# Message products two groups ahead, alternated tile by tile with the products of destination sums, in a graph layer

**Trace summary.** One profiled execution on the slowest core, in us unless ns is written; L12 is line 12 of the kernel. 1 busy time (PEld: TensorE's weight loads), 2 busy tenths in 40 slices (PEclk: granted clock), 3 DMA queues, 4 the chain that ended last, 5 costly groups with the idle time before them and its releaser, 6 DMA issues.

```text
span 989.9 us, 21860 instructions
## 1 busy us (share of the span) xinstructions
PE 773.9 (78%) x4750; PEld 622.5 (63%) x4822; DVE 662.5 (67%) x1590; ACT 380.2 (38%) x648; POOL 717.1 (72%) x762
## 2 busy tenths in 40 slices
PE   1744695666438888888878888989999899899998
PEld 1714472222138777777777777777777778777784
DVE  7667868788835555555577775666767766766665
ACT  2743597666413333333344443222222222222230
POOL 6777777777777777777777777777777777777730
PEclk9856798556559999999999999999999999999999
DMA  9476523333543333333444433333333323332313
GB/s 294 119 269 179 132 72 75 81 80 80 131 104 74 72 73 73 76 73 72 91 102 92 100 72 83 66 64 77 64 66 75 67 64 76 64 66 64 67 42 98
DMA packets 102661, 91.31 MB, mean 92 GB/s; under 512 B 73637, under 2 KB 78389, under 8 KB 102408
## 3 DMA queue, kind: packets, MB, share of 16 engines
q1 hardware_dynamic: 76144, 51.04, 19.6%
q0 software_dynamic: 24256, 37.31, 17.6%
q10 hardware_dynamic: 2136, 1.62, 0.6%
HBM read 72.00 MB, written 14.54 MB: 87 GB/s over the span
## 4 chain that ended last, share of the span: by engine, by line
SPq 29%; PE 29%; issue 13%; DVE 11%; ACTq 7%; ACT 5%; DMA 4%; DVEq 1%
SPq L596 15%; PE pd L989 9%; PE pb L1001 7%; ACTq L823 5%; PE pc L978 4%; DVE ring L1332 4%; SPq L538 4%; SPq L589 4%; PE pc L876 3%; SPq L524 2%; ACTq L413 2%; SPq L580 2%; DMA big_a<-zeros 2%; PE pa L918 1%; DMA xs<-x_stack 1%
## 5 line engine op out<-in xcount | busy, mean ns | idle before, releaser
L642 POOL DMA_INDIRECT ring<-p_table,src_idx x710 | 671.2, 945 | 216.5 <-issue 194.9
L989 PE MATMUL pd<-hm 128*97 128x193 f32 x1564 | 292.8, 329 | 0.0
L978 PEld LDWEIGHTS pc<-w3q,r_sb 128*128 128x128 f32 x1564 | 201.4, 194 | 101.8 <-issue 50.2
L978 PE MATMUL pc<-w3q,r_sb 128*128 128x96 f32 x1564 | 210.1, 278 | 64.5 <-issue 30.7
L989 PEld LDWEIGHTS pd<-hm 128*97 128x97 f32 x1564 | 246.0, 166 | 3.4
L799 ACT ACTIVATE r_sb<-pa 128x512 f32<-128x512 f32 x196 | 116.7, 596 | 274.2 <-issue 173.3
L1285 DVE TENSOR_TENSOR gram<-gram,pd 97x97 f32<-97x97 f32 x196 | 50.2, 256 | 174.6 <-PE pd L989 166.6
L809 ACT ACTIVATE hm<-pc 128x384 f32<-128x384 f32 x196 | 96.1, 490 | 181.6 <-DVE pc L1279 173.2
L1182 DVE BATCH_NORM_STATS2 edge_st<-r_sb 96x512 f32 (+1 forms) x196 | 121.5, 675 | 35.6 <-ACT r_sb L761 34.2
L1279 DVE TENSOR_TENSOR pc<-pc,ring 128x384 f32<-128x384 f32 x194 | 108.4, 559 | 43.2 <-PE pc L978 42.8
L1001 PE MATMUL pb<-ring 128*128 128x288 bf16 x784 | 112.4, 287 | 21.7 <-DVE ring L1332 21.7
(11 more groups left out here) (125 smaller groups left out, 477.9 us busy)
## 6 DMA issues: line engine op xcount, KB each, us to landing
w3q<-q_table SPq DMA_DIRECT2D x782, 11.2 KB
ring<-p_table,src_idx POOLq DMA_INDIRECT x710
ln_buf<-p_table ACTq DMA_DIRECT2D x704, 0.4 KB
xs<-x_stack SPq DMA_DIRECT2D x98, 72.0 KB
x_stack<-ring SPq DMA_DIRECT2D x6, 980.0 KB, 5.6
xs<-x_stack SPq DMA_DIRECT2D x98, 60.0 KB
ln_buf<-p_table SPq DMA_DIRECT2D x320, 0.4 KB
ring<-in_x_nodes SPq DMA_DIRECT2D x5, 480.0 KB, 10.8
```

The costliest lines, as they stand in the source:

```text
L642: nc.gpsimd.indirect_dma_start(out=ring[:, tile * C:(tile + 1) * C], out_offset=None, in_=table, in_offset=bass.IndirectOffsetOnAxis(ap=id ...
L978: last = nc.tensor.matmul(pc[:, j % 2, t * C:(t + 1) * C], r_sb[:, j % 2, t * TILE:(t + 1) * TILE], w3q[:, j, t, :], start=True, stop=True)
L989: last = nc.tensor.matmul(pd[0:M1, j % 2, 0:HW], hm[:, j, t, WIN:HW], hm[:, j, t, :], start=(t == 0), stop=(t == n - 1))
```

**Starting point.**

| what | value |
|---|---|
| time, median of 3 runs | 986.55 us (986.41 to 986.78) |
| span of the profiled execution | 989.9 us |
| busy: TensorE, VectorE, ScalarE, GpSimd | 773.9, 662.5, 380.2, 717.1 us |
| `gram` additions (one per group), 300 to 500 us | 67 |
| `gram` additions, 500 to 600 us | 32 |
| `gram` additions, each 100 us from 600 to 900 us | 24 |
| GpSimd's gathers of line 642 from `p_table` | 710, 945 ns each, 216.5 us idle before them in all |
| TensorE's products of line 978 waiting for the edges' relu, 330 to 980 us | 25.2 us, 28 times |
| last addition of source rows (group 195) | at 967.81 us |

**Computes.**

```python
def mlp(h, W, b, gamma, beta):              # normalised over all rows
    h = relu(h @ W + b)
    return gamma * (h - mean(h, 0)) * rsqrt(var(h, 0) + EPS) + beta

h = relu(layernorm(x))                       # (6250, 96)
node = mlp(h, W_node, ...)
edge = mlp(edge_attr, W_edge, ...)           # (100000, 4) -> (100000, 96)
msg = mlp(concat([h[src], h[dst], edge]), W_msg, ...)
out = x + segment_sum(msg, dst) + node
```

**Patch.** TensorE now makes the edge features three groups ahead (before: two) and the message products two groups ahead (before: one). The four message products of group g+2 alternate, tile by tile, with the four products of destination sums of group g, after the waits of both. The one-hot products that gather `NEAR` rows stand after `edges` and ahead of those waits; before, they stood between the message products and the destination sums. ScalarE's relu of the edges is one group further ahead. VectorE adds source rows to group g+1 first, then takes in the sums of group g-1, then builds the one-hot rows of group g+2; before it built these rows first and took in the sums of group g last. The work itself is the same.

```diff
@@ -812,6 +812,7 @@
 
                 keep_edges(0, 0)
                 keep_edges(0, 1)
+                keep_edges(0, 2)
                 keep_messages(0, 0)
 
                 def load_far(n):
@@ -826,7 +827,7 @@
                 far_nodes = None
                 act.wait_ge(src_in, 16)
                 for g in range(NG):
-                    keep_edges(0, g + 2)
+                    keep_edges(0, g + 3)
                     keep_messages(0, g + 1)
                     for n in far_part(g, 0, FAR_BY_ACT * FAR_T, 2):
                         load_far(n)
@@ -965,7 +966,7 @@
                                      xs[:, g // 2 % 4, j % 2 * GROUP:j % 2 * GROUP + n * TILE],
                                      start=True, stop=True).then_inc(edge_lin, 1)
 
-                def products(i, j):
+                def products_ready(i, j):
 
                     i, j = at(i, j)
                     if not exists(i, j):
@@ -974,21 +975,34 @@
                     pe.wait_ge(edge_relu, g + 1)
                     pe.wait_ge(q_in[j], i * (16 * TPG) + 16 * n)
                     wait(pe, msg_relu, g - 1)
-                    for t in range(n):
-                        last = nc.tensor.matmul(pc[:, j % 2, t * C:(t + 1) * C], r_sb[:, j % 2, t * TILE:(t + 1) * TILE],
-                                                w3q[:, j, t, :], start=True, stop=True)
-                    last.then_inc(pre_summed, 1)
-
-                def window_sum(i, j):
-
-                    g, n = num(i, j), tiles(i, j)
+
+                def product(i, j, t):
+
+                    i, j = at(i, j)
+                    if not exists(i, j) or t >= tiles(i, j):
+                        return
+                    g = num(i, j)
+                    last = nc.tensor.matmul(pc[:, j % 2, t * C:(t + 1) * C], r_sb[:, j % 2, t * TILE:(t + 1) * TILE],
+                                            w3q[:, j, t, :], start=True, stop=True)
+                    if t == tiles(i, j) - 1:
+                        last.then_inc(pre_summed, 1)
+
+                def window_ready(i, j):
+
+                    g = num(i, j)
                     pe.wait_ge(msg_relu, g + 1)
                     wait(pe, win_added, g - 1)
                     pe.wait_ge(hot_built, g + 1)
-                    for t in range(n):
-                        last = nc.tensor.matmul(pd[0:M1, j % 2, 0:HW], hm[:, j, t, WIN:HW], hm[:, j, t, :],
-                                                start=(t == 0), stop=(t == n - 1))
-                    last.then_inc(win_summed, 1)
+
+                def window_part(i, j, t):
+
+                    g, n = num(i, j), tiles(i, j)
+                    if t >= n:
+                        return
+                    last = nc.tensor.matmul(pd[0:M1, j % 2, 0:HW], hm[:, j, t, WIN:HW], hm[:, j, t, :],
+                                            start=(t == 0), stop=(t == n - 1))
+                    if t == n - 1:
+                        last.then_inc(win_summed, 1)
 
                 def gather_near(n):
 
@@ -1005,18 +1019,26 @@
 
                 edges(0, 0)
                 edges(0, 1)
-                products(0, 0)
+                for g in range(2):
+                    products_ready(0, g)
+                    for t in range(TPG):
+                        product(0, g, t)
+                    if g == 0:
+                        edges(0, 2)
 
                 def fast(i):
                     for j in range(BODY):
-                        edges(i, j + 2)
-                        products(i, j + 1)
+                        edges(i, j + 3)
                         if isinstance(i, int) and num(i, j) >= NG - 2:
 
                             keep_clock(W_GATHER[num(i, j) - (NG - 2)])
                         for n in near_turns(num(i, j)):
                             gather_near(n)
-                        window_sum(i, j)
+                        products_ready(i, j + 2)
+                        window_ready(i, j)
+                        for t in range(TPG):
+                            product(i, j + 2, t)
+                            window_part(i, j, t)
                 for i in range(LOOPS):
                     fast(i)
             with pe.Else():
@@ -1278,8 +1300,9 @@
                         rows = ring[:, slot(g) * (TPG * C):slot(g) * (TPG * C) + n]
                     V.tensor_tensor(pc[:, j % 2, 0:n], pc[:, j % 2, 0:n], rows, ALU.add).then_inc(pre_added, 1)
 
-                def add_sums(i, j, base):
-                    g, n = num(i, j), tiles(i, j)
+                def add_sums(g):
+                    j = g % BODY
+                    base = dve.value_load(bases[0:1, g:g + 1], min_val=0, max_val=N - 1)
                     dve.wait_ge(win_summed, g + 1)
                     wait(dve, gram_added, g)
                     V.tensor_tensor(gram[:, :], gram[:, :], pd[0:M1, j % 2, WIN:HW], ALU.add).then_inc(gram_added, 1)
@@ -1338,15 +1361,16 @@
                     for j in range(BODY):
                         near_parts(num(i, j))
                         near_sum(num(i, j))
-                        base = dve.value_load(bases[0:1, bass.ds(num(i, j), 1)], min_val=0, max_val=N - 1)
+                        add_gathered(i, j + 1)
+                        if num(i, j) > 0:
+                            add_sums(num(i, j) - 1)
                         build_hot(i, j + 2)
-                        add_gathered(i, j + 1)
-                        add_sums(i, j, base)
                         near_hots(num(i, j) + 1)
                         if j == 1:
                             add_node(i)
                 for i in range(LOOPS):
                     fast(i)
+                add_sums(NG - 1)
                 dve.wait_ge(gram_added, NG)
                 dve.wait_ge(win_added, NG)
                 dve.sem_inc(messages_done, 1)
```

**After the run.** Change in run time: -0.18%.

The changed kernel takes 985.77 us, the kernel before 987.12 us in the same comparison (medians of 20 runs each). The ratio is 0.9982, with a 95% interval of 0.9975 to 0.999: 1.8 us faster by the ratio (1.35 us by the two medians), where 5 us had been forecast.

What follows compares the result with a forecast made beforehand. The prediction took GpSimd's gathers to cap the gain: about 6 us up to group 185 plus 1 us from the ten groups behind, at most, taken as 5 us for late signals. It predicted 981.5 us, range 975.5 to 986.5.

Steps and rivals of the forecast that it cites:

- the 6 us of the forecast: Up to group 185's added rows: about 6 us can be won, from 942.11 us towards its last gather's end near 934.5 us.
- the lead of two groups would free the loop: From 600 to 940 us: products and sums two groups apart give VectorE and ScalarE a whole group of slack.
- the one for one-hot blocks: TensorE's 21.7 us of waiting for VectorE's one-hot blocks could mostly go, in the stretch from 600 to 940 us.
- The 25.2 us for the edges' relu: TensorE's 25.2 us of waiting for the edges' relu could mostly go, counted to the stretch from 600 to 940 us.
- the first stage, paced by SyncE's DMA issues, would gain nothing: From 300 to 520 us, 2.99 us per group: nothing gained; perhaps 1 us from the next hundred microseconds.
- the gathers cap the gain at group 185: GpSimd's unchanged gathers cap the gain: group 185's last ends near 934.5 us and lands a little later.
- its sum of 7: 6 + 1 us at most, taken as 5 us because a group's signal is given behind later gathers.
- the ten groups behind would give 1 us: The ten groups behind group 185 may save 0.1 us each.
- 0.1 us saved in every group: Alternating message products and sums on TensorE saves loads, estimated at 0.1 us per group.
- waits for the products' inputs might hold back the sums: Strongest way to slower: SyncE's loads 0.1 us late in 80 groups hold back ready sums, 994 us; slower overall had chance 0.12.

**Why the forecast was right in its limit and wrong in its size.**

The main cause: in the changed kernel GpSimd's indirect gathers, which the change leaves alone, set the time of the loop's end, and in a usual run of the kernel before only about 1.3 us lay between that limit and its own pace, not the 6 us of the forecast. By itself the change shortens the kernel by about 10 us; the gathers take some 8 us of that back. With the gathers of eight groups left out of both kernels, the changed one took 976.68 us and the one before 986.77 us; with all gathers it was 985.77 us against 987.12 us, a ratio of 0.9982 (0.9975 to 0.999). With the gathers of a single group left out the changed kernel took 980.66 us against 985.56 us on the same chip, 4.9 us for four gathers of 1.25 us (four of its five runs lay at 980 to 982 us, one at 987.6 us). In its usual run GpSimd's work counts in full in the changed kernel; the kernel before gained nothing that can be measured from eight groups less (0.9994, 0.9972 to 1.0017).

Point by point:

- **That the lead of two groups would free the loop:** right in the result. With the limit of the gathers out of the way the kernel took 10 us less, and the chain of waits ran through TensorE's own products, where before it alternated between TensorE, VectorE's one-hot blocks and ScalarE's DMA issues. Of the waits that were to go from 600 us on, the one for one-hot blocks went: with the gathers of eight groups left out it was 20.9 us from 600 to 940 us in the kernel before and nil in the changed one. The 25.2 us for the edges' relu were counted to the wrong stage: 18.2 us of them lie before 600 us and 6.3 us from 600 to 940 us, and in the changed kernel these were 31.4 and 5.5 us. TensorE's other waits grew, so that its waits from 600 to 940 us come to about 31 us in either kernel; by what means the loop became faster is not shown.
- **That the first stage, paced by SyncE's DMA issues, would gain nothing:** wrong, without weight for the time. From 300 to 600 us the changed kernel's trace has 104 groups against 99, and its chain of waits no longer runs through SyncE. The lead so won was used up once the gathers set the pace.
- **That the gathers cap the gain at group 185:** right. In the changed kernel VectorE waited 22.2 us in 11 waits for GpSimd's signal, from 800 us on; group 185's rows were added at 937.25 us, 1.6 us after the record of their last gather ended. The forecast had put that time at a little over 934.5 us; GpSimd itself ran 1.2 us later in this trace. That the signal is held back by later gathers, for which the forecast took 2 us off its sum of 7, was not seen: the signal stands at 937.1 us, with 13 of the 14 later gathers still to end.
- **That 6 us lie between that limit and the kernel before:** this is the step that failed, a term of the right kind with a wrong size. The 6 us were read from one trace of the kernel before, with group 185 at 942.11 us and a span of 989.9 us. Timed runs lie 1.8 us above their spans (985.79 and 984.0, 988.91 and 987.1), so that trace stands for a run of 991.7 us, 5 us above the median. The forecast took the gain off the median of the timed runs all the same. In a second trace of the kernel before, with a span of 987.1 us, group 185 came at 939.24 us and only 3.1 us were to spare; in a run of median length it is about 1.3 us, an estimate from these two. Of that, too, a part was lost, as the limit moved: GpSimd's signal for group 185 stands at 936.0 and 936.1 us in the two traces of the kernel before, and at 937.1 and 936.4 us in two of the changed one; whether the change or chance moved it is open.
- **That the ten groups behind would give 1 us:** right in size, by luck. They took 23.85 us against 25.70 us, and 0.8 us of that went to a longer way from the last addition to the end. But the forecast's reason, 0.1 us saved in every group, doesn't show by itself: with the gathers of eight groups left out of both kernels, the same ten groups took 27.2 us in the changed one and 25.6 us in the one before. In the full kernel the rows of groups 186 and 187 are added at 939.14 and 940.84 us without a wait for TensorE, which fits that TensorE had run ahead while VectorE waited for the gathers; that it is the reason was not tested. Together, 1.3 us, less 0.3 to 1.1 us for the moved limit, and 1.0 us make 1.2 to 2.0 us, where 1.8 us were measured by the ratio and 1.35 us by the medians.
- **That waits for the products' inputs might hold back the sums and make the kernel slower, to 994 us:** not seen in the time; the kernel is faster, and some 10 us faster once GpSimd is relieved. (0.1 us in 80 groups added to the median of 986.55 us is 994.6 us.)

That an engine which issues DMAs almost without a gap is a limit of its own, of descriptor generation and not of the data's way, is said in the Trainium skill, "Perfetto Trace Analysis", section "What 'DMA-bound' means". This case's trace agrees: GpSimd's 710 gathers stand 0.30 us apart on average, while the core's 16 DMA engines are about a third busy (a DMA share of 0.31 to 0.41 from 300 to 900 us).

How much of the 10 us is the alternation and how much the lead stays open: without the alternation, and with eight groups' gathers left out, the kernel took 977.83 us against 976.68 us, within the spread of four runs each. Why the loop, once free, made 27 groups in one stretch of 100 us and 23 in the next is known in part: in the second the granted clock of TensorE was 0.95 on average, which by estimate accounts for about one of the four groups.

**What to carry to other kernels.**

Before pricing a faster loop, find the engine that runs without a pause and ask when its last piece of work lands: that time, not the sum of the waits removed, is what the loop can gain up to, and leaving out a little of that engine's work in both kernels shows at once what the change is worth without it. Read the room to such a limit from an execution of usual length: where the span of the profiled run, with the usual gap between span and time, is above the median of the timed runs by about as much as the gain in question, the gain may be nothing but that difference. To use the rest of this change, GpSimd has to gather fewer groups; here one group less gave 4.9 us by the medians.

**What the runs showed of the hardware.**

An indirect gather of 128 rows held GpSimd for 0.945 us on average before the change and 0.947 us after it, and the next followed 0.30 us later; the 2 ns more added up to 1.2 us at the last of the 710. The record of a gather ends before its rows are there: GpSimd's signal for the last gather of group 185 came 1.5 us after that record's end, and from a gather's issue to its landing it took 2.4 us at least and 2.9 us in the median of the changed kernel's trace. In the Trainium skill, "Perfetto Trace Analysis", section "DMA Instruction — SWDGE (GPSIMD)", the end of such a record is the end of descriptor generation and not that of the transfer, and this trace agrees.

Alternating message products and destination sums took 2.31 us per group against 2.39 us in blocks, with the same instructions and no waits between.
